# Two attentions of a decoder layer: where the row maxima are placed on TensorE, and ScalarE copying one maximum's scores in four

**Trace summary.** One profiled execution on the slowest core, in us unless ns is written; L12 is line 12 of the kernel. 1 busy time (PEld: TensorE's weight loads), 2 busy tenths in 40 slices (PEclk: granted clock), 3 DMA queues, 4 the chain that ended last, 5 costly groups with the idle time before them and its releaser, 6 DMA issues.

```text
span 1511.3 us, 24648 instructions
## 1 busy us (share of the span) xinstructions
PE 1429.3 (95%) x9882; PEld 803.6 (53%) x9902; DVE 864.1 (57%) x1768; ACT 717.6 (47%) x1079; POOL 583.0 (39%) x657
## 2 busy tenths in 40 slices
PE   8999999999999988899999999998999999997997
PEld 5677853333333366785633334653333334766996
DVE  3388656769989382146845783356888881222321
ACT  4544235666666653334264555433556655332331
POOL 3053143224333416320114564403787886405111
PEclk9999999999999999999999999998999999998999
DMA  6000000000200067664000001403000000743000
GB/s 222 1 1 1 0 11 1 15 15 16 57 18 18 3 232 253 204 213 42 2 21 1 1 2 57 126 0 132 1 2 2 2 29 1 287 153 128 8 13 9
DMA packets 75208, 86.94 MB, mean 58 GB/s; under 512 B 27161, under 2 KB 60917, under 8 KB 73942
## 3 DMA queue, kind: packets, MB, share of 16 engines
q1 hardware_dynamic: 72182, 79.10, 16.6%
q0 software_dynamic: 2912, 6.26, 1.1%
HBM read 64.25 MB, written 21.37 MB: 57 GB/s over the span
## 4 chain that ended last, share of the span: by engine, by line
PE 82%; DVE 8%; POOL 5%; issue 3%; ACT 2%; another core or an unknown queue 0%; DMA 0%; POOLq 0%; DVEq 0%; ACTq 0%
PE psum L1647 11%; PE psum L1666 9%; PE psum L1611 6%; PE psum L4045 6%; PE psum L736 4%; PE psum L3306 4%; PE psum L3297 4%; PE psum L1851 3%; PE psum L1689 3%; PE psum L4056 3%; PE psum L2781 2%; PE psum L2787 2%; PE psum L3275 2%; PE psum L724 2%; PE psum L751 2%
## 5 line engine op out<-in xcount | busy, mean ns | idle before, releaser
L1770 DVE TENSOR_REDUCE a_nm<-psum 128x1 f32<-128x512 f32 x384 | 250.3, 685 | 89.1 <-PE psum L1611 77.7
L1770 DVE TENSOR_REDUCE xa_nm<-psum 128x1 f32<-128x512 f32 x256 | 161.8, 683 | 49.6 <-PE psum L1611 44.0
L1701 ACT ACTIVATE a_w<-psum 128x1024 f32<-128x1024 f32 x86 | 83.4, 1021 | 61.5 <-PE psum L1647 61.5
L1701 ACT ACTIVATE xn<-psum 128x1024 f32<-128x1024 f32 (+1 forms) x96 | 86.2, 949 | 51.0 <-PE psum L1647 51.0
L1701 ACT ACTIVATE xa_w<-psum 128x1024 f32<-128x1024 f32 (+2 forms) x96 | 79.7, 885 | 19.6 <-PE psum L1647 19.4
L1647 PE MATMUL psum<-a2qT,a2kT 32*128 32x512 f32 x512 | 84.9, 616 | 0.0
L1611 PE MATMUL psum<-a2kr,a2qr 32*128 32x512 bf16 x256 | 78.7, 391 | 4.9 <-DVE a_nm L1770 3.9
L1611 PEld LDWEIGHTS psum<-a2kr,a2qr 32*128 32x128 bf16 x256 | 21.7, 92 | 104.0 <-DVE a_nm L1770 81.3
L1611 PE MATMUL psum<-xa_ckr,xa_cqr 32*128 32x512 bf16 x256 | 65.7, 382 | 1.7 <-POOL xa_ckr L1898 1.0
L1643 PE MATMUL psum<-a_mrow,onesb 3*128 3x512 bf16 x384 | 61.1, 391 | 1.7 <-ACT xnT L1701 0.9
L670 POOL TENSOR_SCALAR pf_kdd<-pf_kdd 128x1024 f32<-128x1024 f32 x8 | 22.2, 2775 | 97.4 <-ACT pf_kdd L841 97.4
(11 more groups left out here) (588 smaller groups left out, 3426.6 us busy)
## 6 DMA issues: line engine op xcount, KB each, us to landing
mo_w<-in_L_ffn_W SPq DMA_DIRECT2D x14, 1024.0 KB
sw_wv<-in_L_ffn_w_v SPq DMA_DIRECT2D x4, 2048.0 KB, 18.9
scratch_a2v<-co_stages SPq DMA_DIRECT2D x16, 256.0 KB
scratch_a2k<-co_stages SPq DMA_DIRECT2D x16, 256.0 KB
a2kT<-scratch_a2k SPq DMA_DIRECT2D x8, 512.0 KB, 8.0
a2v<-scratch_a2v SPq DMA_DIRECT2D x4, 1024.0 KB, 11.8
sw_wp<-in_L_ffn_w_proj SPq DMA_DIRECT2D x4, 1024.0 KB, 19.8
scratch_yd<-zero SPq DMA_DIRECT2D x8, 256.0 KB, 2.2
```

The source lines that it names most:

```text
L1701: e.activation(self.weights(n, c)[:, 2 * jj:2 * jj + 2, lo:S], ps[:, pr:pr + 2, lo:S], ACT.Exp, scale=self.scale).then_inc(*self.weighed.m ...
L1770: e.tensor_reduce(self.nm[n % 3][:, q, part, h:h + 1], view, AX.X, ALU.max, negate=True).then_inc(*self.max_taken.mark(*i))
```

**Old kernel.**

- median of 3 runs: 1487.07 us
- span of the profiled execution: 1511.3 us
- TensorE matmuls busy: 1429.3 us (95%)
- VectorE busy: 864.1 us (57%)
- ScalarE busy: 717.6 us (47%)
- GpSimd busy: 583.0 us (39%)
- reductions to the maxima of a1 and a2 (L1770, a_nm): 384, 250.3 us busy, first at 765.2, last at 1241.1 us

**Task.**

```python
H, D, C1, C2, S, M, B, W = (16, 32, 256, 128, 512, 128, 2, 4)
q = jnp.einsum('bsc,hcd->bhsd', xn, wq)
k = jnp.einsum('btc,hcd->bhtd', yn, wk)
v = jnp.einsum('btc,hcd->bhtd', yn, wv)
a = jax.nn.softmax(jnp.einsum('bhsd,bhtd->bhst', q, k) * D ** (-0.5), axis=-1)
if causal:      # a1 only; the mask comes after the softmax
    s, t = (a.shape[-2], a.shape[-1])
    mask = (jnp.arange(t)[None, :] > jnp.arange(s)[:, None]).astype(a.dtype)
    a = a * mask
o = jnp.einsum('bhst,bhtd->bhsd', a, v)
```

**Change tried.** For the two attentions (`kept` is set for them alone) a step's maxima are placed so: before the scores one of heads 2 and 3 whose bank ScalarE copies into an SBUF tile (step "keep"), and a second one of heads 2 and 3 if a bank is soon free, otherwise between the two pairs of scores; after the scores, two of heads 0 and 1. None is placed between values and denominators any more. VectorE reduces the kept one from SBUF (step "take_kept"), behind the second one. There are two SBUF tiles of 128x512. The model's delay until the parts are ready goes from 2.2 to 3.6.

```diff
+    def parts_due(self, n):
...
-            self.ready[n] = self.vector + (0.1 if self.folded else 2.2)
+            self.ready[n] = self.vector + (0.1 if self.folded else 3.6 if self.a.kept else 2.2)
+    def keep(self, step):
+        self.left.remove(step)
+        groups = [step[1][3]]
+        self.begin("rows", groups, self.free())
+        self.occupy(self.ROUNDED, groups)
+        bank = self.a.bank_of[step] = self.bank()
+        self.scalar = max(self.scalar, self.now + self.ROUNDED + self.SEEN) + self.KEEP
+        self.banks[bank] = self.scalar + self.HELD - self.TAKE
+        self.held = step[1], self.scalar
+        self.a.keep_next(step[1])
+        yield "keep", step[1]
+
+    def held_taken(self):
+        if self.held:
+            item, until = self.held
+            self.held = None
+            self.vector = max(self.vector, until + self.SEEN) + self.TAKE
+            yield "take_kept", item
+            yield from self.parts_due(item[0])
+    def pair_kept(self, n):
+        if self.fits(n, "rows"):
+            yield from self.keep(self.chosen((2, 3)))
+        if self.fits(n, "rows") and self.free() <= self.could("rows", [3]) + self.slack:
+            yield from self.place(self.chosen((2, 3)))
+            yield from self.held_taken()
+
+    def between_scores(self, n):
+        if self.held:
+            if self.fits(n, "rows"):
+                yield from self.place(self.chosen((2, 3)))
+            yield from self.held_taken()
+
+    def pair_behind(self, n):
+        for count in range(2):
+            if self.fits(n, "rows"):
+                yield from self.place(self.chosen((0, 1)))
+
     def before_scores(self, n, c):
         yield from self.rows(n)
+        if self.a.kept:
+            yield from self.pair_kept(n)
+            return
...
     def after_scores(self, n, late):
+        if self.a.kept:
+            yield from self.pair_behind(n)
+            return
...
     def between_columns(self, n):
         yield from self.rows(n)
-        for count in range(2):
+        for count in range(0 if self.a.kept else 2):
...
                 yield "score", (n, c, 0)
+                pace.scores(n, c, (0,))
+                yield from pace.between_scores(n)
                 yield "score", (n, c, 1)
-                pace.scores(n, c)
+                pace.scores(n, c, (1,))
                 yield from pace.after_scores(n, late)
...
+            elif step == "keep":        (ScalarE)
+                kept, before = self.kept_at(i)
+                w.wait_ge(*self.maxed.at(*i))
+                if before:
+                    w.wait_ge(*self.max_taken.at(*before))
+                e.activation(kept[:, :], ps[:, self.pair_of("max", *i), :], ACT.Copy).then_inc(*self.max_kept.mark(*i))
...
+            elif step == "take_kept":   (VectorE)
+                n, q, part, h = i
+                w.wait_ge(*self.max_kept.at(*i))
+                if n > 2 and i in self.items(n)[0:4]:
+                    w.wait_ge(*self.max_parts.at(n - 3, 2))
+                e.tensor_reduce(self.nm[n % 3][:, q, part, h:h + 1], self.kept_at(i)[0][:, :], AX.X, ALU.max, negate=True).then_inc(*self.max_taken.mark(*i))
...
+                self.attention.keep_maxima(att)
```

More of the change, by code:

```diff
@@ L1032 @@
 class Pace:
-    ROUNDED, EXACT, SWITCH, SEEN, TAKE, HELD = 0.213, 0.853, 0.1, 0.2, 0.6, 0.715
+    ROUNDED, EXACT, SWITCH, SEEN, TAKE, HELD, KEEP = 0.213, 0.853, 0.1, 0.2, 0.6, 0.715, 0.55
     SLACK = 0.15
@@ L1105, in place @@
         yield step
+        if not self.held:
+            yield from self.parts_due(n)
+    def parts_due(self, n):
         if ("max_parts", n) in self.left and not any(left[0] == "max" and left[1][0] == n for left in self.left):
@@ L1194, in between_columns, with scores @@
             yield from self.place(self.chosen((0, 1)))
-    def scores(self, n, c):
+    def scores(self, n, c, halves=(0, 1)):
         s, full = self.a.number(n, c), 1 - self.a.first_query(n, c) / S
-        for jj in (0, 1):
+        for jj in halves:
             pair = (2 * jj, 2 * jj + 1)
@@ L1237, in __init__ @@
     def __init__(self, k, tag, owner, jobs, d, scale, mem, upper=False, causal=False, weights=(), outs=(), group=1):
-        self.group, self.folded = group, d < 32
+        self.group, self.folded, self.kept = group, d < 32, []
         self.k, self.tag, self.owner, self.jobs, self.d, self.scale, self.upper = k, tag, owner, jobs, d, scale, upper
@@ L1267, in __init__, with keep_maxima, keep_next, kept_at @@
         self.weighed, self.raw_copied, self.den_copied = (k.by_scalar(tag + n) for n in ("_weighed", "_raw_copied", "_den_copied"))
+    def keep_maxima(self, mem):
+        self.kept = [self.k.sb(f"{self.tag}_kept{i}", [P, S], F32, mem) for i in range(2)]
+        self.max_kept = self.k.by_scalar(self.tag + "_max_kept")
+    def keep_next(self, item):
+        self.kept_items.append(item)
+    def kept_at(self, item):
+        i = self.kept_items.index(item)
+        return self.kept[i % 2], self.kept_items[i - 2] if i > 1 else None
     def keep_outs(self, outs):
@@ L1315, in start @@
     def start(self):
-        self.coming, self.given, self.bank_of = list(self.maxima()), 0, {}
+        self.coming, self.given, self.bank_of, self.kept_items = list(self.maxima()), 0, {}, []
     def give(self, count):
@@ L1581, in tensor_steps @@
             if step == "max":
-                self.tensor_max(e, w, *i)
+                self.tensor_max(e, w, *i, self.max_taken)
+            elif step == "keep":
+                self.tensor_max(e, w, *i, self.max_kept)
             elif step == "warm":
@@ L1594, in tensor_steps, with tensor_max @@
                 self.tensor_den(e, w, *i)
-    def tensor_max(self, e, w, n, i, part, h):
+    def tensor_max(self, e, w, n, i, part, h, left):
         job = self.jobs[n]
-        bank = self.open_max(w, ("max", (n, i, part, h)), (self.tag, "max", n, i, part, h), self.max_taken.at(n, i, part, h))
+        bank = self.open_max(w, ("max", (n, i, part, h)), (self.tag, "max", n, i, part, h), left.at(n, i, part, h))
         if "first" in self.fills and ("max", (n, i, part, h)) == self.coming[0]:
@@ L1770, in vector_steps @@
                     e.tensor_reduce(self.nm[n % 3][:, q, part, h:h + 1], view, AX.X, ALU.max, negate=True).then_inc(*self.max_taken.mark(*i))
+            elif step == "take_kept":
+                n, q, part, h = i
[3 more added lines that the diff above has]
+                e.tensor_reduce(self.nm[n % 3][:, q, part, h:h + 1], self.kept_at(i)[0][:, :], AX.X, ALU.max, negate=True).then_inc(*self.max_taken.mark(*i))
             elif step == "max_parts" and not self.in_parts(i) and i == len(self.jobs) - 1:
```

**Predicted.** TensorE sets the pace in the attentions; 0.2 us of 0.31 for 64 steps of the second and 24 of the first, about 17 us, less 2 us for job ends, gives 1472 us, between 1460 and 1490 us.

**After the run.** Run time went down by 1.2%.

The kernel takes 1468.52 us after the change (median of 4 runs, 1460.52 to 1473.39) and 1486.29 us before it (4 runs): 17.8 us less, a ratio of 0.9879 with a 95% interval of 0.9849 to 0.991.

The account below looks back on a forecast made before the run.

Parts of the forecast that it names:

- The matmul that stood alone: Maximum between values and denominators in the second attention: moving it beside the scores takes a step from 3.37 to 3.06 us.
- The two attentions: 0.2 us gained in each of 64 steps of the second attention and 24 of 32 of the first, about 17 us.
- the ends of jobs: In both attentions, 2 us taken off the gain, since four maxima a step is exactly the rate needed and nothing catches up.
- Three engines with a tenth to spare: In a second-attention step of 3.06 us, VectorE and GpSimd need about 2.7 us, ScalarE 2.55 with the copy; some 10% spare.
- The other side: Late maxima hold TensorE at each of 16 jobs for some 1.5 us and more; about 1495 us, slower by over 0.2% 0.18.
- strongest danger: In the attentions, VectorE's SBUF read and GpSimd's additions interfere; TensorE waits some 1.5 us and more at each of 16 jobs.
- The other danger: The kept maximum holds up VectorE's queue, a job's last maxima come late; TensorE waits some 1.5 us and more per job.

**Why the prediction was right.**

The main cause of the 17.8 us (1486.29 to 1468.52 us, 0.9879 of before) is that the four maxima of a step now run beside the scores and the bank of one of them is freed early by ScalarE's copy. In the second attention a job of eight steps fell from 28.11 to 25.93 us. With the same order on TensorE, but every maximum reduced by VectorE from PSUM, a job takes 28.8 us and the kernel 1491.24 us, 1.0041 of before.

**The matmul that stood alone.** The prediction took 0.31 us as the price of the maximum between values and denominators, let a step fall from 3.37 to 3.06 us, and counted 0.2 us of it, because the other engines come close. Over whole jobs a step fell by 0.27 us, from 3.51 to 3.24, and a plain step takes 2.96 us. The direction is right and the size was taken a quarter too small. But the 0.31 us were not simply to be had by moving that matmul: this needed the copy, as the 28.8 us a job without it show.

**The two attentions.** It counted 12.8 us for the second and 4.8 us for the first, and took 2 us off for the ends of jobs. With the second changed alone the kernel took 0.9899 of before, 15.0 us; with the first alone 0.997, 4.5 us. Among runs with the same granted clock they give 16.3 and 8.0 us, so both were counted too small, and nothing had to come off.

**Some luck in the number.** It forecast 15 us less, and the first measurement gave 17.8. At the same granted clock the change is worth some 23 to 24 us, as the same kernel run again shows (23.1 us, 1486.32 to 1463.23). Two of its first four runs had a low clock, 0.980 and 0.982, and took some 10 us more than the other two, which the prediction did not reckon with. So the number came closer than the sum behind it.

**Three engines with a tenth to spare.** VectorE, GpSimd and ScalarE were to have some 10% left. In 60 us of the second attention they are busy 51.51, 52.58 and 47.23 us, so this holds, and no step waits long for GpSimd. The working had a slip: it divided VectorE's 48.22 of 60 us into steps of 3.37 us and got 2.7 us, less than the 2.74 us that it gave to the maxima alone. A step of a whole job takes 3.51 us on average, which makes 2.8 us. And free time was not what mattered on ScalarE: with its copy made twice each step takes 0.3 us more and the kernel 20 us more at the same clock, and the waits that grew are TensorE's for the copied bank, 29.8 us in place of 9.1 in a window of 140 us.

**What it left out.** The prediction treated ScalarE's copy as a load that must fit in, and gave the gain to the new place. With the new order and no copy the pair of maxima behind the scores starts 1.77 us into the step and not 1.14. And the place between the columns was not a mere cost either. Closing it in the kernel before, with its other rules as they were, took 1552.67 us (1.046), because too few maxima were made in a step and TensorE stood at the end of every job for some 5 us more; opening it again in the changed kernel took 1510.6 us (1.0159). Order, place and copy work only together, and the forecast was right without having seen that.

**The other side.** The strongest danger named was that VectorE's read of SBUF and GpSimd's additions get in each other's way. For the reductions themselves this did not come: 676 ns from SBUF, 681 ns from PSUM, and GpSimd's additions 1272 ns before and 1273 after. It came at another instruction, once in a job: the minimum of two SBUF operands, 0.17 us before and 0.66 us after, which ends when GpSimd's addition ends. With a reduction of one operand it took 0.19 us in the middle of such an addition, and a job 25.46 us. So it cost some 0.5 us a job, not the 1.5 us and more that this danger needed. The other danger, a late last maximum at the job's end, did not come: the minimum over a job's maxima ends at 1137.79 us, and TensorE turns their parts from 1140.94 and begins the job's scores at 1141.86.

The planner's longer delay for the parts, 3.6 for 2.2, has no part in it: with 2.2 its plan for both attentions comes out the same, step for step.

What stays open: whether the shorter attentions make a low clock more frequent (4 of 10 runs of the changed kernel have less than 0.988, 8 of 63 of the kernel before), and what the longer steps of 3.28 us wait for. With the copy made twice the bank comes free later and ScalarE also has more to do; the waits speak for the bank, but the two were not parted.

**What to carry to other kernels.**

When a few PSUM banks circulate between TensorE and one reader, what an added copy by an idle engine brings is the bank's earlier release, even where it saves the reader no time; test it by giving the work back to the reader with the order unchanged, as here 1.0041 against 0.988 of before. Before taking away a slot that costs time, check that what is produced in it still keeps up with what is used in a period, since a deficit is paid at the next point where all of it must be there: here TensorE stood some 5 us more at the end of every job, and 1.6 us went to the lower clock behind it. A schedule made by a planner has to be judged by its length over a whole period (here 28.11, 25.93, 25.46 us a job), which separates changes that the medians of the whole kernel do not. And where runs of one kernel differ by their granted clock, compare them at the same clock: here that brought out the 3.8 us of the last of these changes and the 8 us of the first attention, which the medians hid.

**What the runs showed of the hardware.**

- A VectorE instruction with two operands in SBUF stood until GpSimd's running addition was over: 0.66 us for 128x16, ended 0.03 us after the addition. It took 0.17 to 0.18 us where no addition ran or where it came in the last 0.15 us of one, as in the kernel before, and a one-operand reduction of the same data took 0.19 us in the middle of such an addition. The Trainium skill says this in SBUF — State Buffer, Who interferes with whom: an instruction of VectorE with two SBUF inputs contends with a GpSimd instruction that reads SBUF, because its second input comes through a read interface that the two engines share, and one with at most one SBUF input, outside the 2-port modes, does not contend. The trace agrees on both.
- Reading the 512 scores from SBUF in place of PSUM made VectorE's reduction 5 ns faster (681 to 676), no more.
- After TensorE had been busy for only 1.99 of 5 us at a job's end, its granted clock was 0.50 from 1163 to 1168 us, and the step behind took 5.40 us, where it takes 3.77 us at full clock in the kernel before. A stop of some 5 us cost 1.6 us more behind it.
- One kernel's runs differ by their mean granted clock, and their time with it: 1485.8 us at 0.993 to 0.994 (21 runs of the kernel before) and 1496.9 us at 0.980 to 0.985 (6 runs), 1.0 to 1.2 us for 0.001 of clock.
